# Two-layer convolution kernel: layer 1's first image loaded inside layer 0, image 0 taken out of the loop, outer sampling patches narrowed

## The chip, the cores and the metric

The kernel runs on one core of one Trainium2 chip. Time is device microseconds (us) of one execution; lower is better.

## The reference, cut to what matters

```python
# x: (8, 128, 64, 64) float32
x = x + deform_conv(group_norm(x))        # layer 0
x = x + spectral_conv(group_norm(x))      # layer 1

def deform_conv(x):                       # 3x3 taps, dilation 2, 2 offset groups
    om = grouped_conv(x, offset_w) + offset_b       # offsets and masks
    off, mask = om[offset channels], 2 * sigmoid(om[mask channels])
    # each tap reads x bilinearly at (grid + tap + off), times mask
    val = bilinear_gather(x, py, px) * mask
    return einsum('bgckhw,ogck->bohw', val, weight)

def spectral_conv(x):
    xf = rfft2(x)                         # both halves of the rows kept, 32 columns
    mixed = einsum('bixy,ioxy->boxy', xf, w1 | w2)  # a 128x128 complex matrix per mode
    return irfft2(mixed)
```

All arithmetic is float32. The mixing weights of layer 1 are 268 MB and are read once.

## The kernel before, in words

`build` runs three parts, each a block with its own buffers: layer 0 (`build_l0`), a general version of layer 0 that runs only when an offset is too large (`build_general`, not taken here), and layer 1 (`build_l1`). Layer 0 leaves its result x1 in a scratch tensor in device memory (`x1_scratch`, in the profile's names x_scratch).

**Layer 0** goes through 8 images b of 9 steps t (`TILES`). A step samples one tile of the image: `sample` (L629-652) multiplies, for each of 17 patches j of the padded input (`NPATCH`), four 64x64 blocks of the patch (row half h, offset group d) with a slice of the sampling matrix `samp`: 36 rows (9 taps of 4 rows) by 4 columns, 144 columns in all. Three patches fill one group of a v_ps bank; the banks of a half alternate, so group g+2 waits until group g has been copied to `val`: the upper half by ScalarE (`upper_values`, L336), the lower by VectorE (`lower_values`, L493). In float32 each such product is two weight loads and two matmuls in the trace. The ninth step does nine patches a half of 96 columns. The matrix `samp` comes from VectorE, which computes hat functions of the offsets (`hats`, L511-518) and their outer products (`weights`, L526); TensorE turns them (`turn_weights`, L697) and ScalarE copies them (`weights_turned`, L361). Then `conv` (L712-716) applies the 3x3 weights, and VectorE adds the input band (L578).

Steps 0 and 8 also prepare the next image: `first_step` and `last_step` put the offset convolution (`maps_tap`, L665) between the turns, ScalarE adds the bias (`maps_bias`, L343), TensorE sorts the maps by pixel (L677), and ScalarE copies them (L354, L355). The statistics of image b+2 (`measure`, `moments`, `variance`, `shift` on VectorE, `group_mean` and its kin on TensorE, `root` on GpSimd) and its normalizing (`normalize`, L326, from raw x in `xraw`) follow as well. GpSimd's `centre` (L308) subtracts the means from pixel-major input for the patches; SyncE issues all transfers of layer 0 in program order, each behind its waits.

In front of the loop stand the statistics and maps of image 0, its first turns, and, before the loop's first `sample(0, 0)`, VectorE's statistics of image 1, two sets of hats and one of weights. `all_images` runs images 0 to 5 in a hardware loop and images 6 and 7 unrolled.

**Layer 1**: `spectrum` first takes each image through eight chunks: a transpose (L1314), a copy (L1188), a column transform (L1395), a copy, and VectorE's statistics (L1251). SyncE loads image 0 in three parts at its start (L1165, L1166), then image 1, then four blocks of mixing weights (L1169), and each later image when the one two before it is done (L1162). Then 32 columns of modes are mixed (L1331) with weights that stream through the four-slot `pool4` (L1176). `inverse` transforms back in 64 chunks; VectorE adds x1 (L1483) and GpSimd stores each image in halves (L1463). The statement that issues them is

```python
pool.wait_ge(s_oc, NCH * b + NCH // 2 * (half + 1))
pool.dma_start(out[b, :, part], xr[b % NR][:, part]).then_inc(s_st[b % NR], 16)
```

## Time and profile before

| | us |
|---|---|
| median of 3 runs | 2227.15 |
| lowest, highest | 2222.78, 2230.12 |
| the profiled execution, its own time | 2223.14 |
| its span, first to last instruction | 2221.0 |
| TensorE (PE) busy | 1999.6, 90% |
| VectorE (DVE) busy | 1348.9, 61% |
| ScalarE (ACT) busy | 887.6, 40% |
| GpSimd (POOL) busy | 131.1, 6% |
| mean granted TensorE clock | 0.987 |

The span is 2.1 us shorter than the execution's own time. PE is the matmul unit, PEld its weight loads, SPq the queue of SyncE. A matmul's duration in the trace contains its pipeline, so that matmuls one after the other overlap and a busy TensorE is not at its peak; weight loads show its pace more finely. In a row of a timeline, equal instructions are merged: start, duration of the whole, engine, line, operation, result and operands, count, and in brackets the idle time before it with what ended it ("issue": nothing that the profile shows). Layer 0 ends at about 1362 us of the span, layer 1's first phase at about 1474, the mixing at about 2127.

### The profile page before, as it was taken

How to read it: one execution, taken by the hardware profiler on the slowest of the kernel's cores; microseconds unless marked ns; L12 is line 12 of the kernel's file. 1: busy time of each engine (PE TensorE's matmuls, PEld its weight loads, DVE VectorE, ACT ScalarE, POOL GpSimd, SP SyncE). 2: the span in 40 equal slices, each digit the busy share in tenths (PEclk: the TensorE clock that was granted, in tenths of full speed). 3: DMA queues.
4: the chain of work that ended last, by engine and by line, in shares of the span. 5: the costliest groups of instructions: out<-in, count | busy, mean ns of one | idle time of the engine just before them, and what ended most of it. 6: DMA issues, size and time to landing. Idle time of an engine off the chain costs nothing. (4 is left out here: it accounts for less than half of the span.)

```text
span 2221.0 us, 66836 instructions
## 1 busy us (share of the span) xinstructions
PE 1999.6 (90%) x28053; PEld 1560.8 (70%) x28053; DVE 1348.9 (61%) x2064; ACT 887.6 (40%) x1685; POOL 131.1 (6%) x99
## 2 busy tenths in 40 slices
PE   4799999999999999999999997988887888787798
PEld 1577677677676777676776776976666666666688
DVE  4787687687687687786776862764334343434334
ACT  2454544544544543544644542622222222222243
POOL 3110010100010000010010000000000000000000
PEclk9899999999999999999999998989999999999999
DMA  6254354355254254363343333559999999999988
GB/s 206 77 170 115 93 157 129 84 153 141 71 162 134 71 171 123 82 174 109 102 120 101 88 100 135 232 198 419 416 412 419 414 413 416 417 414 415 413 332 331
DMA packets 122648, 484.65 MB, mean 218 GB/s; under 512 B 14064, under 2 KB 48112, under 8 KB 73200
## 3 DMA queue, kind: packets, MB, share of 16 engines
q1 hardware_dynamic: 120048, 463.52, 59.5%
q0 software_dynamic: 2304, 16.78, 1.8%
q8 instruction: 235, 3.85, 0.7%
q14 instruction: 61, 0.50, 0.1%
HBM read 429.65 MB, written 50.59 MB: 216 GB/s over the span
## 5 line engine op out<-in xcount | busy, mean ns | idle before, releaser
L361 ACT ACTIVATE samp<-turn_ps 128x512 f32<-128x512 f32 x624 | 347.6, 597 | 256.9 <-PE turn_ps L697 256.5
L526 DVE TENSOR_TENSOR outer<-rowh,near 128x768 f32<-128x768 f32 (+1 forms) x464 | 376.7, 872 | 115.2 <-PE turn_ps L697 115.2
L1331 PE MATMUL l_ps<-pool,xin 128*16 128x128 f32 x8192 | 277.6, 277 | 126.4 <-DMA pool<-wspec 120.2
L697 PEld LDWEIGHTS turn_ps<-table_ident,outer 128*128 128x128 f32 x2496 | 286.8, 142 | 148.1 <-issue 109.4
L650 PE MATMUL v_ps<-samp,patch 64*64 64x144 f32 x9248 | 331.5, 286 | 25.6 <-DVE val L493 14.9
L697 PE MATMUL turn_ps<-table_ident,outer 128*128 128x128 f32 x2496 | 343.8, 277 | 7.7 <-ACT samp L361 7.4
L336 ACT ACTIVATE val<-v_ps 128x432 f32<-128x432 f32 (+1 forms) x408 | 203.3, 504 | 367.6 <-PE v_ps L650 363.9
L650 PEld LDWEIGHTS v_ps<-samp,patch 64*64 64x64 f32 x9248 | 278.3, 134 | 82.5 <-issue 79.7
L1331 PEld LDWEIGHTS l_ps<-pool,xin 128*16 128x16 f32 x8192 | 204.9, 97 | 180.6 <-DMA pool<-wspec 150.9
L1243 DVE COPY xin<-l_ps 128x512 f32<-128x512 f32 x128 | 88.6, 692 | 366.9 <-PE l_ps L1331 283.7
L493 DVE COPY val<-v_ps 128x432 f32<-128x432 f32 (+1 forms) x384 | 218.0, 581 | 90.5 <-PE v_ps L650 75.0
L715 PE MATMUL conv_ps<-val,wcs 128*128 128x384 f32 (+1 forms) x768 | 270.5, 434 | 0.0
L712 PE MATMUL conv_ps<-val,wcs 128*128 128x512 f32 x384 | 195.9, 595 | 0.5 <-ACT val L336 0.5
L716 PEld LDWEIGHTS conv_ps<-val,wcs 128*128 128x128 f32 x768 | 145.3, 189 | 62.0
L716 PE MATMUL conv_ps<-val,wcs 128*128 128x128 f32 (+1 forms) x768 | 187.9, 326 | 0.0
L1201 ACT ACTIVATE xin<-l_ps 128x256 f32<-128x256 f32 x128 | 49.0, 383 | 280.5 <-PE l_ps L1367 277.1
L308 POOL TENSOR_TENSOR stage<-xn,mu 128x512 f32<-128x512 f32 x64 | 105.9, 1655 | 891.5 <-issue 566.9
L665 PE MATMUL v_ps<-xpad,wof 64*32 64x512 f32 x2304 | 138.0, 604 | 8.0 <-ACT xpad L326 7.4
L715 PEld LDWEIGHTS conv_ps<-val,wcs 128*128 128x128 f32 x768 | 126.0, 191 | 7.6 <-issue 0.5
L1210 ACT ACTIVATE slots<-l_ps 128x512 f32<-128x512 f32 x64 | 62.7, 1063 | 137.6 <-PE l_ps L1384 137.6
L578 DVE TENSOR_TENSOR band<-conv_ps,band 128x512 f32<-128x512 f32 x64 | 44.2, 691 | 115.4 <-PE conv_ps L716 115.4
L511 DVE TENSOR_TENSOR near<-omt,base 128x1152 f32<-128x1152 f32 x64 | 86.0, 1344 | 21.0 <-ACT omt L354 21.0
(107 smaller groups left out, 1952.1 us busy)
## 6 DMA issues: line engine op xcount, KB each, us to landing
pool<-wspec SPq DMA_DIRECT2D x256, 1024.0 KB, 8.7
patch<-xn_scratch SPq DMA_DIRECT2D x288, 256.0 KB, 4.5
xn<-xq SPq DMA_DIRECT2D x64, 256.0 KB, 4.8
band<-x SPq DMA_DIRECT2D x64, 256.0 KB, 2.7
xn_scratch<-stage SPq DMA_DIRECT2D x64, 256.0 KB, 4.9
x_scratch<-band SPq DMA_DIRECT2D x64, 256.0 KB, 4.7
xin<-x_scratch SPq DMA_DIRECT2D x15, 1024.0 KB, 7.1
xraw<-x SPq DMA_DIRECT2D x7, 2048.0 KB, 8.5
```

The costliest lines, as they stand in the source:

```text
L308: pool.tensor_tensor(stage[c % 4][:], xn[c % 2][:].rearrange("p (a c) -> p a c", c=C), mu[:, None, :].to_broadcast([128, 4, C]), ALU.subtr ...
L336: act.activation(val[t % 2][:, k0:, 0:4, 12 * g:12 * g + n], v_ps[0][g % 2][:, 0:432].rearrange("p (k r c) -> p k r c", r=4, c=12)[:, k0:, ...
L361: act.activation(samp[:, :, 4 * k:4 * k + 4, 2 * (k % 3):2 * (k % 3) + W], turn_ps[bank(i, k)][:].rearrange("p (g r c) -> p g r c", g=DG, ...
L493: dve.tensor_copy(val[t % 2][:, :, 4:8, 12 * g:12 * g + n], v_ps[1][g % 2][:, 0:432].rearrange("p (k r c) -> p k r c", r=4, c=12)[:, :, :, ...
L526: return dve.tensor_tensor(dst, rows[:, :, :, None].to_broadcast([128, n, WIN, WIN]), cols[:, :, None, :].to_broadcast([128, n, WIN, WIN]) ...
L650: ins = pe.matmul(out[:, k0:, 4 * slot:4 * slot + 4], patch[t % 2][64 * h:64 * h + 64, j, CG * d:CG * (d + 1)], samp[64 * h:64 * h + 64, d ...
L665: ins = pe.matmul(off_ps[i][OMP * slot:OMP * (slot + 1), :], wof[CG * g:CG * (g + 1), k, :], xpad[CG * g:CG * (g + 1), at:at + 8, dx:dx + ...
L697: ins = pe.transpose(turn_ps[bank(i, k)][:, 256 * g + 128 * j:256 * g + 128 * j + 128], src, ident[:])
L712: ins = pe.matmul(out, wcs[:, k, :], val[i][:, k, :, cols], start=(k == 0), stop=False)
L715: pe.matmul(out[:, 0:8 - n, :], wcs[:, k, :], val[i][:, k, n:8, cols], start=False, stop=False)
L716: ins = pe.matmul(out[:, 8 - n:8, :], wcs[:, k, :], val[1 - i][:, k, 0:n, cols], start=False, stop=(k == 8))
L1331: ins = pe.matmul(m_ps[n % 2][32 * j:32 * j + 2 * B, q * C:(q + 1) * C], xs[n % 2][:, k, (1 - r) * B:(3 - r) * B], wt[:, k % (NB // 2), r, :],
```

## The change

- Raw x's buffer in layer 0 becomes `first_x`, allocated in front of all three parts and also the first of layer 1's two image buffers. In step 4 of image 7, SyncE waits until the last image has been normalized and loads x1's image 0 into it, in two halves. Layer 1 no longer loads image 0. The general part loads it at its end.
- The last image's result is stored in quarters instead of halves.
- Image 0 stands in front of the loop, which runs over images 1 to 5. Its step 0 is special (`first_of_all`): TensorE samples tile 0 before the statistics of image 1; VectorE copies the sampled values, then does the statistics, then `hats(0, 1)` and `weights(0, 1)`, the bound, `hats` 2 and 3 and `weights(0, 2)`. ScalarE copies the upper values before image 1 is normalized.
- Five float32 matmuls of 512 columns stand behind the first statistics, on a bank that nobody reads then.
- In `first_step` the turn of tap 6 stands ahead of the last tap of the offset convolution, and ScalarE copies it before the bias.
- The outermost patches (j = 0 and j = 16) are multiplied with 8 of their 12 rows in each third of `samp`: 96 columns instead of 144. What is left out is zero or is not read.

```diff

-        xraw = sb("xraw", [128, PIX])
+        xraw = first_x
...
-            with eng.Fori(0, B - 2) as b:
+        def all_images(eng, step, first=None):
+            (first or step)(0, 0, True, True)
+            for t in range(1, TILES):
+                step(0, t, True, True)
+            with eng.Fori(1, B - 2) as b:
                 for t in range(TILES):
                     step(b, t, True, True)
             for t in range(TILES):
...
+                if not prep and t == 4:
+                    sp.wait_ge(s_norm, PRIME + NCH * B)
+                    for i in range(2):
+                        part = slice(PIX // 2 * i, PIX // 2 * (i + 1))
+                        sp.dma_start(first_x[:, part], x1[0, :, part]).then_inc(s_first[i], 16)
...
             def first_step(b):
                 weights_turned(b, 1, range(2))
                 scale_weights(b)
-                weights_turned(b, 1, range(2, 6))
+                weights_turned(b, 1, range(2, 7))
                 maps_bias(b + 1, 0)
-                weights_turned(b, 1, (6, 7))
-                weights_turned(b, 1, (8,))
+                weights_turned(b, 1, range(7, TAPS))
                 for i in range(2):
...
-            first_rows(1)
-            all_images(act, step)
+            def first_of_all(b, t, prep, ahead):
+                upper_values(0, 0)
+                first_rows(1)
+                act.wait_ge(s_smp, sampled(0, 0))
+                first_step(0)
+            all_images(act, step, first_of_all)

...
-            moments(1)
-            variance(1)
-            shift(1)
-            bound(0, 0)
-            hats(0, 1)
-            hats(0, 2)
-            for ky in range(3):
-                weights(0, 1, ky)
-            all_images(dve, step)
+            def first_of_all(b, t, prep, ahead):
+                lower_values(0, 0)
+                moments(1)
+                variance(1)
+                shift(1)
+                hats(0, 1)
+                for ky in range(3):
+                    weights(0, 1, ky)
+                bound(0, 0)
+                for c in (2, 3):
+                    hats(0, c)
+                for ky in range(3):
+                    weights(0, 2, ky)
+            all_images(dve, step, first_of_all)

...
-                            out = v_ps[h][g % 2][CG * d:CG * (d + 1), 0:432].rearrange("p (r c) -> p r c", c=12)
-                            ins = pe.matmul(out[:, k0:, 4 * slot:4 * slot + 4], patch[t % 2][64 * h:64 * h + 64, j, CG * d:CG * (d + 1)],
-                                            samp[64 * h:64 * h + 64, d, k0:, 4 * j:4 * j + 4], start=True, stop=True)
+                            out = v_ps[h][g % 2][CG * d:CG * (d + 1), 0:432].rearrange("p (y r c) -> p y r c", y=3, c=12)
+                            src = samp[64 * h:64 * h + 64, d].rearrange("p (y r) c -> p y r c", y=3)
+                            x0, x1 = 4 * (j == NPATCH - 1), 12 - 4 * (j == 0)
+                            ins = pe.matmul(out[:, k0 // 12:, x0:x1, 4 * slot:4 * slot + 4], patch[t % 2][64 * h:64 * h + 64, j, CG * d:CG * (d + 1)],
+                                            src[:, k0 // 12:, x0:x1, 4 * j:4 * j + 4], start=True, stop=True)

...
+                    if k == 8:
+                        turn_weights(b, 1, 6)
                     maps_tap(b + 1, 0, k)
-                turn_weights(b, 1, 6)
                 turn_weights(b, 1, 7)
                 turn_weights(b, 1, 8)
...
+            for _ in range(5):
+                pe.matmul(conv_ps[:], ident[:], samp[:, 0, 0:8, 0:64], start=True, stop=True)
             maps(0, 0)
             sort_maps(0, 0)
             pe.wait_ge(s_om, PRIME + 2)
             maps(0, 1)
             sort_maps(0, 1)
-            group_mean(1)
-            group_variance(1)
-            spread_mean(1)
             for k in range(TAPS):
                 turn_weights(0, 0, k)
-            all_images(pe, step)

+            def first_of_all(b, t, prep, ahead):
+                sample(0, 0, True)
+                group_mean(1)
+                group_variance(1)
+                spread_mean(1)
+                first_step(0)

+            all_images(pe, step, first_of_all)
             pe.wait_ge(s_fl, 1)
             pe.transpose(x_ps[0:1, 0:128], fcol[:], ident[:]).then_inc(s_flp, 1)
...
-        xin = [sb(f"xin{i}", [128, PIX]) for i in range(2)]
+        xin = [first_x, sb("xin1", [128, PIX])]

...
-            for i in range(2):
-                sp.dma_start(xin[0][:, 1024 * i:1024 * i + 1024], x1[0, :, 1024 * i:1024 * i + 1024]).then_inc(s_first[i], 16)
-            sp.dma_start(xin[0][:, PIX // 2:], x1[0, :, PIX // 2:]).then_inc(s_x[0][1], 16)

...
-                for half in range(2):
-                    part = slice(PIX // 2 * half, PIX // 2 * (half + 1))
-                    pool.wait_ge(s_oc, NCH * b + NCH // 2 * (half + 1))
+                n = 4 if b == B - 1 else 2
+                for i in range(n):
+                    part = slice(PIX // n * i, PIX // n * (i + 1))
+                    pool.wait_ge(s_oc, NCH * b + NCH // n * (i + 1))
-                pool.wait_ge(s_st[i], 32 * len(range(i, B, NR)))
+                pool.wait_ge(s_st[i], 32 * len(range(i, B, NR)) + (32 if i == (B - 1) % NR else 0))

...
```


The order on VectorE in front of the loop, before (the first row is image 1's statistics; L493 is the copy of sampled values of tile 0, behind the loop's branch):

```order
L440 BN_STATS stats<-xraw 128x6 x8
L445 BN_AGGR mv<-stats 128x2
...
L471 TENSOR_TENSOR gs<-gs 128x1
L498 TENSOR_REDUCE fmax<-omt 128x1
L511 TENSOR_TENSOR near<-omt,base 128x1152
...
L518 SCALAR_TENSOR_TENSOR rowh<-near,omt 128x576
...
L526 TENSOR_TENSOR outer<-rowh,near 128x12x64 x2
...
L493 COPY val<-v_ps 128x9x4x12
```

and now:

```order
L456 BN_STATS stats<-first_x 128x6 x8
L461 BN_AGGR mv<-stats 128x2
L509 COPY val<-v_ps 128x9x4x12 x5
L509 COPY val<-v_ps 128x9x4x8
L467 COPY gs<-x_ps 128x1
...
L487 TENSOR_TENSOR gs<-gs 128x1
L527 TENSOR_TENSOR near<-omt,base 128x1152
...
L542 TENSOR_TENSOR outer<-rowh,near 128x12x64 x2
...
L514 TENSOR_REDUCE fmax<-omt 128x1
```

The copies of tile 0 moved from behind two sets of hats and one of weights to a place in front of image 1's statistics; the bound moved behind the weights.

TensorE from the maps of image 0 to the sort in its first step (L722 and L726, now L747 and L751, are image 1's statistics, L697, now L722, the turns, L650, now L675, the sampling), before:

```order
L677 MATMUL v_ps<-select,om 128x108 x8
L722 MATMUL x_ps<-mv,table_group 128x1
L726 MATMUL x_ps<-gs,table_group 128x1
L730 MATMUL x_ps<-diag,ones 128x128
L697 MATMUL turn_ps<-table_ident,outer 128x128 x36
...
L650 MATMUL v_ps<-samp,patch 64x36x4 x12
...
L665 MATMUL v_ps<-xpad,wof 32x512 x24
```

and now:

```order
L702 MATMUL v_ps<-select,om 128x108 x8
L722 MATMUL turn_ps<-table_ident,outer 128x128 x36
L675 MATMUL v_ps<-samp,patch 64x3x8x4 x4
L675 MATMUL v_ps<-samp,patch 64x36x4 x60
L675 MATMUL v_ps<-samp,patch 64x3x8x4 x4
L747 MATMUL x_ps<-mv,table_group 128x1
...
L690 MATMUL v_ps<-xpad,wof 32x512 x16
L722 MATMUL turn_ps<-table_ident,outer 128x128 x4
L690 MATMUL v_ps<-xpad,wof 32x512 x8
L722 MATMUL turn_ps<-table_ident,outer 128x128 x8
L702 MATMUL v_ps<-select,om 128x108 x8
```

The statistics moved behind the sampling of tile 0, one turn moved ahead of the last eight products of the offset convolution, and the first and last four products of a tile became narrower.

SyncE at the start of layer 1, before:

```order
L1165 DMA xin<-x_scratch 128x1024 x2
L1166 DMA xin<-x_scratch 128x2048
L1162 DMA xin<-x_scratch 128x2048 x2
L1169 DMA pool<-wspec 128x2048 x4
```

and in image 7, then at the start of layer 1, now:

```order
L212 DMA band<-x 128x512
L275 DMA first_x<-x_scratch 128x2048 x2
L228 DMA patch<-xn_scratch 32x2048 x4
...
L1198 DMA xin<-x_scratch 128x2048 x2
L1202 DMA pool<-wspec 128x2048 x4
```

Image 0's load moved from the head of layer 1's queue to a place in front of the patches of image 7's tile 7.

## Rows read from the trace of the kernel before

**Rows 1.** Windows by stage: busy us of each engine, clock, DMA share, GB/s.
```profile
101.00:1354.00 1253.00, 1231.44 (x15545) 908.63 (x15544) 922.09 (x1281) 614.04 (x1201) 94.55 (x60) 1.00 0.43 119
...
1474.00:2130.00 656.00, 527.77 (x10200) 438.40 (x10193) 252.12 (x504) 147.54 (x258) 0.00 (x0) 0.99 1.00 412
```

**Rows 2.** Waits of PE: us in total, times, longest us.
```profile
PE l_ps L1331 <- DMA pool<-wspec: 120.2, 130, 2.6
PE v_ps L650 <- DVE val L493: 14.9, 5, 10.6
```

**Rows 3.** Timeline of PE, 16 to 101 us.
```profile
16.52 0.78 PE L730 MATMUL x_ps<-diag,ones 128*128 128x128 f32 x2
...
24.71 10.75 PE L665 MATMUL v_ps<-xpad,wof 64*32 64x512 f32 x144 [7.41 <-ACT xpad L326]
...
38.86 7.99 PE L665 MATMUL v_ps<-xpad,wof 64*32 64x512 f32 x144
...
59.32 7.48 PE L697 MATMUL turn_ps<-table_ident,outer 128*128 128x128 f32 x36
...
80.25 5.22 PE L650 MATMUL v_ps<-samp,patch 64*64 64x144 f32 x88 [10.64 <-DVE val L493]
...
101.12 5.12 PE L650 MATMUL v_ps<-samp,patch 64*64 64x144 f32 x136
```

**Rows 4.** Timeline of DVE, 50 to 80 us.
```profile
50.15 4.83 DVE L440 BATCH_NORM_STATS2 stats<-xraw 128x6 f32<-128x512 f32 x8
...
63.56 0.29 DVE L466 COPY mu<-x_ps 128x128 f32<-128x128 f32 x1 [3.71 <-POOL stage L308]
...
64.82 1.35 DVE L511 TENSOR_TENSOR near<-omt,base 128x1152 f32<-128x1152 f32 x1
...
70.01 1.35 DVE L511 TENSOR_TENSOR near<-omt,base 128x1152 f32<-128x1152 f32 x1
...
74.26 5.36 DVE L526 TENSOR_TENSOR outer<-rowh,near 128x768 f32<-128x768 f32 x7
```

**Rows 5.** Windows, PE alone: us, busy (count), clock, DMA share, GB/s.
```profile
64.00:66.00 2.00, 1.94 (x13) 0.87 0.70 224
...
84.00:86.00 2.00, 2.00 (x38) 0.75 0.05 12
```

**Rows 6.** Timelines of DVE and PEld in tile 2 of image 0, and tile 8 of image 5.
```profile
118.27 0.69 DVE L578 TENSOR_TENSOR band<-conv_ps,band 128x512 f32<-128x512 f32 x1 [1.32 <-PE conv_ps L716]
119.08 1.34 DVE L493 COPY val<-v_ps 128x432 f32<-128x432 f32 x2
119.76 1.46 PEld L650 LDWEIGHTS v_ps<-samp,patch 64*64 64x64 f32 x48 [0.28 <-issue]
...
1033.70 1.03 PEld L650 LDWEIGHTS v_ps<-samp,patch 64*64 64x64 f32 x48 [0.33 <-issue]
```

**Rows 7.** Timelines of ACT and PE at the end of image 0's first step.
```profile
96.70 1.09 PE L697 MATMUL turn_ps<-table_ident,outer 128*128 128x128 f32 x8
96.96 1.26 ACT L343 ACTIVATE om<-v_ps,bof 128x512 f32<-128x512 f32 x2 [2.25 <-PE v_ps L665]
98.77 0.65 PE L697 MATMUL turn_ps<-table_ident,outer 128*128 128x128 f32 x4 [0.97 <-ACT samp L361]
99.26 1.93 PE L677 MATMUL v_ps<-select,om 128*128 128x108 f32 x16
```

**Rows 8.** Timelines of SPq and PE at the start of layer 1.
```profile
1370.19 1.61 SPq L1165 DMA_DIRECT2D xin<-x_scratch  x2
...
1374.13 1.97 PE L1314 MATMUL l_ps<-table_ident,xin 128*128 128x128 f32 x8 [10.97 <-DMA xin<-x_scratch]
...
1398.34 0.66 PE L1314 MATMUL l_ps<-table_ident,xin 128*128 128x128 f32 x4 [1.34 <-DMA xin<-x_scratch]
```

**Rows 9.** The last POOL issue, and DMA issues of 2206 to 2221 us with landing.
```profile
2215.05 0.53 POOL L1463 DMA_DIRECT2D out<-pool  x1 [4.41 <-DVE pool L1483]
...
out<-pool POOLq DMA_DIRECT2D x2, 1024.0 KB, 4.1
```

More of the change, by code:

```diff
@@ L286, in _ @@
                 sp.wait_ge(s_st[i], PRIME + 16 * B * NCH // 2)
+            for i in range(2):
+                sp.wait_ge(s_first[i], 16)
         @block.gpsimd
@@ L893, in _ @@
                 sp.wait_ge(s_st, PRIME + 16 * B)
+                sp.dma_start(first_x[:], x1[0]).then_inc(s_again, 16)
+                sp.wait_ge(s_again, 16)
         @block.gpsimd
@@ L1093, in constants_l1, with build_l1 @@
     return {"c_fw": f(fw), "c_fh": f(fh), "c_ih": f(ih), "c_iw": f(iw)}
-def build_l1(nc, x1, wspec, tables, out, B=8):
+def build_l1(nc, x1, wspec, tables, first_x, s_first, out, B=8):
     with ExitStack() as ctx:
@@ L1103, in build_l1, with spectrum @@
         s_xr = [[sem(f"l1_x{i}{h}") for h in range(2)] for i in range(3)]
-        spectrum(nc, x1, wspec, slots, pool4, tables, s_xr, B)
+        spectrum(nc, x1, wspec, slots, pool4, tables, first_x, s_first, s_xr, B)
         inverse(nc, x1, out, slots, pool4, tables, s_xr, B)
-def spectrum(nc, x1, wspec, slots, pool4, tables, s_xr, B):
+def spectrum(nc, x1, wspec, slots, pool4, tables, first_x, s_first, s_xr, B):
     NK, NB = 4, 16
@@ L1150, in image_loaded @@
         def image_loaded(eng, b, q):
-            if b == 0 and q in (0, 2):
-                eng.wait_ge(s_first[q // 2], 16)
-            elif q % 4 == 0:
-                eng.wait_ge(s_x[b % 2][q // 4], 16 * (b // 2 + (0 if b % 2 == 0 and q == 0 else 1)))
+            if q % 4 == 0:
+                if b == 0:
+                    eng.wait_ge(s_first[q // 4], 16)
+                else:
+                    eng.wait_ge(s_x[b % 2][q // 4], 16 * ((b + 1) // 2))
         @block.sync
```

17 lines of the change are left out of this document (9 added, 8 removed).

## The prediction

> **What bounds the kernel now.** I read four views in this order. First the windows by stage, to see which engine or transfer is full where. In layer 0, 1253 us of the span, TensorE is busy for 1231 us at clock 1.00 and the DMA engines at 0.43 [rows 1]: TensorE sets the pace. In the mixing of layer 1 the DMA engines stand at 1.00 and move 412 GB/s, while TensorE has gaps that end with the arrival of weights, 120.2 us of them [rows 1, 2]: transfers set the pace. So work taken off TensorE counts in layer 0 and in the start and end of layer 1, and nothing in the change touches the mixing. Second, TensorE's waits: those on VectorE's copies of sampled values add up to 14.9 us, and one of them alone is 10.64 us [rows 2, 3]. Third, the timelines around that wait, the end of a first step, the start of layer 1 and the end. Fourth, the clock.
>
> One reading needs care. A sampling matmul's duration hides its pipeline, so I take the pace from the weight loads: 48 loads, six patches, in 1.46 us and then 0.28 us without one [rows 6]. The gap is the copy's: VectorE starts the copy of the first group at 119.08 and is done after half of 1.34 us, about 119.7; the third group starts at 119.76.
>
> **The front: image 0.** The change removes the 10.64 us wait, since VectorE no longer puts two sets of hats and a set of products (70.01 to 79.6) ahead of the copies [rows 3, 4]. I follow the new chain.
> - The five added matmuls are ten passes. Eight concurrent passes of the offset convolution with the same 512 columns took 0.44 us at the high clock (7.99 us for 18 sets) [rows 3]. At half that pace one pass is 0.85 us; from 17.3 us on, where the first statistics end [rows 3], ten are done near 24.7 if the clock rises about 5.6 us after they begin. They lie in the wait that ends at 24.71, so they cost nothing; without that cover they would cost up to 8.5 us. They bring the first 144 products from 10.75 to the 7.99 us of the second 144 [rows 3]: 2.8 us earlier.
> - VectorE's measuring moves from 50.15 to 47.4 [rows 4]. The turns no longer stand behind image 1's statistics. They start near 47.5 instead of 59.32, and nine banks, which took 7.48 us partly at the low clock [rows 3], take about 6.5. Sampling of tile 0 begins at 54.3 and, at the 4.9 us that a tile needs, ends at 59.2.
> - Then come image 1's statistics, with VectorE and TensorE in turns. From the end of measuring at 54.98 to the first turn at 59.32 they took 4.3 us [rows 3, 4]: 63.5. But the copy of the means waits for GpSimd to be done with image 0, and that chain hangs on transfers, not on TensorE: it ended at 63.5 before [rows 4], and will again. So the added matmuls' 2.8 us mostly end here, at GpSimd.
> - Hats for tile 1 start near 64.2 instead of 64.82, since the bound, in between till now, stands behind them; they take 5.2 us as before (to 70.01), and the first two of seven products 1.8 us [rows 4]. TensorE starts the first step at 71.2 instead of at 85.4 (80.25 and its 5.2 us).
> - It has been idle for 8 us by then, and the granted clock is low. Before, it was still rising in the window of 84 to 86 us, some 5 us after the restart [rows 5]. A restart at 24.71 cost 2.8 us, so I charge 2.8.
> - The first step took 15.7 us (85.4 to 101.12) [rows 3]; with 2.8 more, and 0.4 less by the item after next, it ends at 89.3. VectorE meanwhile has the rest of the products, the bound, two sets of hats (4.3 us each) and seven products (5.4 us): 89.7. That is next to no wait, as the first two groups need no copy.
>
> Sum of the front: 101.1 to 89.3, **11.8 us**. Bounds: 9 (each hats set slowed as the one at 64.82) and 14 (clock for nothing).
>
> The first rule weighed here: in 59.32 to 66.8 TensorE did nothing but transposes, and the granted clock rose within it, 0.87 in the window 64 to 66 [rows 3, 5]. The Trainium skill ("TensorE: Matmul & The Clock Gate", Part 4: PE-mode transpose) says that transpose mode does not count as busy for the gate. By it the sampling of tile 0, behind nine banks of turns, would start slow and the front would gain about 2 us less; the row speaks against it.
>
> **Narrower outer patches.** 96 instead of 144 columns for two patches of each of 8 tiles in 8 images, 128 slots of 8 loads. At 144 columns six patches take 1.43 to 1.46 us, 0.24 each. In the ninth tile, which has 96 columns and the same 64x64 weights, six take 1.03 us, 0.172 each [rows 6]. 128 x 0.068 = 8.7 us. Two places lose some. Where VectorE comes late, the first group's share is gone: the waits other than the long one are few (14.9 less 10.64 in four) [rows 2], and I take 0.8 us off. And after the add at 118.27, which ends at 118.96, the copy starts at 119.08; 0.07 us earlier is just free. So **7.9 us**; lower bound 4.3 (last groups alone), upper 10.2 (streaming in full proportion, 0.08 a slot). The ninth tile gets nothing: its narrow block runs beside a wide one.
>
> **The turn ahead of the last tap.** Now turn 8 waits 0.97 us, because ScalarE copies bank 6 after the bias of 1.26 us, and the sort starts at 99.26, 2.56 us after the last tap [rows 7]. In the new order turn 6 costs its 0.5 us before the tap, the bias is ready 0.26 + 1.26 us after it, and the sort starts at 98.85. 0.4 us in each of seven images, one of them counted: **2.4 us** (1.2 to 3.6).
>
> **The loop.** Image 0 in line saves a few register instructions; the five later entries remain. I cost it at nothing.
>
> **Start of layer 1.** SyncE issues at 1370.19 and TensorE starts at 1374.13 [rows 8]. With the image in place it starts at about 1370.5, with 0.3 us left for whatever else the start holds: 3.6 us. The low clock comes in both kernels. Then the 1.34 us wait at 1398.34: image 2 stood behind 8.4 MB, and now stands behind 6.3 MB; 1.1 us of it go. **4.7 us** (2.5 to 5.3). The load in image 7 is 2 MB ahead of four patch loads that have two tiles' time to arrive. Layer 0 takes 1253 us for 71 tiles [rows 1], 17.6 each, so 35 us; 2 MB at 412 GB/s are 5 us. Hidden.
>
> **The last store.** The last issue at 2215.05 moves 0.5 MB instead of 1 MB; at 412 GB/s [rows 1, 9] that is **1.2 us** (0 to 2.5). The quarter before it goes out 2.3 us earlier.
>
> Sum: 11.8 + 7.9 + 2.4 + 4.7 + 1.2 = 28.0 us. The profiled execution took 2223.1 us, so 2195.1 beside it. It lies 4.0 below the median of the runs, 2227.15; against the median the forecast is **2199 us**.
>
> **The rivals.**
> - *Weight loads set the pace of a narrow slot.* For it: loads stand back to back in a group. Against it: the ninth tile's 0.172 us. If 0.24 stays, 7.9 us are gone: 2207. The Trainium skill ("TensorE: Matmul & The Clock Gate", LDWEIGHTS) gives a load its columns divided by 1.2 GHz, 53 ns for 64. Its Part 3 (The mechanism) overlaps loads only across row groups, which makes 0.21 us a slot of eight; by that the sum would have 3.5 us in place of 7.9. The ninth tile is faster than the rule allows.
> - *VectorE becomes the bound in image 0.* It reaches tile 1's copies at 89.7 by my count, after TensorE. If its hats run as slowly as at 64.82 and GpSimd's chain is 2 us later, the front gains 6: 2205.
> - *The head of layer 1 waits for something else*, or the load placed in image 7 holds up its patches and so doesn't do what it is there for: nothing gained of 4.7, 2204.
> - *The weights' stream gets slower*, the one on the other side. first_x now lies ahead of `pool4`, so every weight block lands 16 KB further on in each partition. 656 us run at 412 GB/s [rows 1]; the gain is eaten at 395 GB/s, and at 385, 7% lower, the time would be 2199 + 46 = 2245. For it there is only that addresses move; against it, the same sizes on the same queue.
>
> **How the numbers follow.** Forecast 0.66, weight loads 0.11, VectorE 0.12, head of layer 1 0.07, weights' stream 0.04. The time is the likeliest case's, 2199. The ends of all terms together give gains of 17 to 36 us, 2191 to 2210, and the cases at 2204 to 2207 lie inside; with the scatter of the runs the range is 2190 to 2211. A measurement tells about 0.3%, 6.7 us, from no change. Of the stream's 0.04, half is slower by more than that; 0.01 of it and some mishap of several terms make 0.03 for within; faster 0.95.
>
> **What would show it.** The first sampling of tile 1 in image 0 near 89 us, no wait of 10 us, GpSimd's root at 63 to 64. Weight loads of the outer patches' slots at 0.17 us a slot instead of 0.24. The sort 2.15 us after the last tap, no 0.97 us wait. TensorE 0.3 us behind the start of layer 1's queue. The mixing still near 656 us at 412 GB/s. The prediction is wrong if tile 1 starts after 93 us, if layer 0 behind that point shrinks by less than 5 us, or if the mixing takes other than 650 to 662 us.

## The result, and the profile after

| | before | after |
|---|---|---|
| median of 6 runs, us | 2226.6 | 2208.47 |
| lowest, highest | 2222.78, 2230.12 | 2206.67, 2214.01 |
| the profiled execution, its own time | 2223.14 | 2206.67 |
| its span | 2221.0 | 2204.9 |
| TensorE busy | 1999.6 | 1990.8 |
| mean granted TensorE clock | 0.987 | 0.99 |

The change is faster by 0.7%: ratio 0.9928 with the interval 0.9912 to 0.9945, some 18 us in the medians and 16.1 us in the spans. The forecast was 2199.0 with the range 2190 to 2211. So the time lies inside the range, and 9.5 us above the forecast: of a gain of 28.0 us, 16.1 came in the profiled pair.

The span falls into seven pieces that can be read off one execution, each from the start of a row to the start of the next.

| piece | before | after | gained | forecast |
|---|---|---|---|---|
| start to tile 1 of image 0 | 101.12 | 89.16 | 11.96 | 11.8 |
| to the last tile of layer 0 | 1250.20 | 1251.49 | -1.29 | 10.3 |
| to the first issue of layer 1's queue | 18.87 | 19.08 | -0.21 | |
| layer 1's transforms, to TensorE's first row that reads `slots` | 93.99 | 90.51 | 3.48 | 4.7 |
| mixing, to the first row of the inverse | 663.96 | 662.82 | 1.14 | 0 |
| inverse, to the last store's issue | 86.91 | 86.91 | 0 | 0 |
| from there to the end | 5.95 | 4.93 | 1.02 | 1.2 |

One piece is wrong by 11.6 us: layer 0 behind the front, which was to shrink by 10.3 (7.9 + 2.4) and grew by 1.3. The rest is nearly as forecast.

The **front**, timeline of TensorE (start us, duration, engine, line, operation, operands, count, [idle before <- what ended it]); the rows answer to [rows 3]:

```profile
17.85 6.17 PE L832 MATMUL conv_ps<-samp,table_ident 128*128 128x512 f32 x10
25.48 7.99 PE L690 MATMUL v_ps<-xpad,wof 64*32 64x512 f32 x144 [1.46 <-ACT xpad L337]
...
55.13 5.04 PE L675 MATMUL v_ps<-samp,patch 64*64 64x96 f32 x136 [0.78 <-ACT samp L372]
...
71.64 1.97 PE L722 MATMUL turn_ps<-table_ident,outer 128*128 128x128 f32 x8 [8.28 <-DVE outer L542]
73.54 3.94 PE L690 MATMUL v_ps<-xpad,wof 64*32 64x512 f32 x48
...
78.44 2.82 PE L690 MATMUL v_ps<-xpad,wof 64*32 64x512 f32 x48
...
87.20 2.04 PE L702 MATMUL v_ps<-select,om 128*128 128x108 f32 x16 [0.40 <-ACT om L354]
89.16 1.89 PE L675 MATMUL v_ps<-samp,patch 64*64 64x96 f32 x48
91.27 0.97 PE L675 MATMUL v_ps<-samp,patch 64*64 64x144 f32 x24 [0.22 <-issue]
```

The five added matmuls lie in the wait for the normalized image, the first 144 products run in 7.99 us instead of 10.75, the 10.64 us wait is gone, and TensorE is idle 8.28 us before its first step and then has the low clock (48 products in 3.94 us, the next 48 in 2.82; the granted clock is 0.50 from 72 to 74 us and 1.00 from 76 on).

**Tile 5 of image 0**, timelines of VectorE and TensorE, and two rows of the same place in image 1 (from 307.20). Before, tile 5 waited 0.41 us in image 0 and not at all in image 1:

```profile
145.70 1.29 DVE L456 BATCH_NORM_STATS2 stats<-first_x 128x6 f32<-128x512 f32 x2 [0.74 <-DMA first_x<-x]
...
151.15 6.44 DVE L542 TENSOR_TENSOR outer<-rowh,near 128x768 f32<-128x768 f32 x7
157.51 0.68 DVE L594 TENSOR_TENSOR band<-conv_ps,band 128x512 f32<-128x512 f32 x1
158.11 1.10 DVE L509 COPY val<-v_ps 128x432 f32<-128x432 f32 x2
158.80 1.46 PE L675 MATMUL v_ps<-samp,patch 64*64 64x144 f32 x40 [1.02 <-DVE val L509]
...
307.20 1.29 DVE L456 BATCH_NORM_STATS2 stats<-first_x 128x6 f32<-128x512 f32 x2 [0.63 <-DMA first_x<-x]
...
312.64 6.43 DVE L542 TENSOR_TENSOR outer<-rowh,near 128x768 f32<-128x768 f32 x7
```

VectorE has no idle time between the statistics and the copies that TensorE's third group waits for. The statistics wait for raw x, and the products take 6.4 us, not the 5.36 of [rows 4]; in before they took 6.43 at this place in four of the six images, and here they do in all six.

**The loop's jump back**, into image 2: VectorE's band addition of image 1's last step, its first copies in image 2, and TensorE's sampling there:

```profile
392.33 0.69 DVE L594 TENSOR_TENSOR band<-conv_ps,band 128x512 f32<-128x512 f32 x1 [1.64 <-PE conv_ps L741]
395.75 1.12 DVE L509 COPY val<-v_ps 128x432 f32<-128x432 f32 x2 [2.73 <-issue]
...
392.76 1.62 PE L675 MATMUL v_ps<-samp,patch 64*64 64x96 f32 x48 [0.47 <-issue]
396.46 3.86 PE L675 MATMUL v_ps<-samp,patch 64*64 64x144 f32 x60 [2.08 <-DVE val L509]
```

VectorE stands still for 2.73 us with nothing in the profile that it waits for, and TensorE then waits 2.08 us for its copy. The same comes in images 3 to 5 (2.43, 2.38, 2.49 us; the second is put down to TensorE, which had been done for over a microsecond). Before, the copy at this place followed its sampling:

```profile
406.14 0.69 DVE L578 TENSOR_TENSOR band<-conv_ps,band 128x512 f32<-128x512 f32 x1 [1.64 <-PE conv_ps L716]
407.36 0.61 DVE L493 COPY val<-v_ps 128x432 f32<-128x432 f32 x1 [0.53 <-PE v_ps L650]
```

The trace also holds VectorE's branch itself (duration in ns three times, then first and last start in us; COMPARE_BRANCH jumps back, FUSED_REGOPS is the next instruction of VectorE behind the jump). The changed kernel, then before:

```profile
L180 DVEq COMPARE_BRANCH  x1: 63/63/63, 392.4 to 392.4; - x1
L180 DVEq FUSED_REGOPS  x1: 63/63/63, 395.6 to 395.6; - x1
```
```profile
L176 DVEq COMPARE_BRANCH  x1: 56/56/56, 406.2 to 406.2; - x1
L176 DVEq FUSED_REGOPS  x1: 63/63/63, 406.5 to 406.5; - x1
```

So the standstill lies between the branch and its target, 3.07 us here against 0.24 before, and no copy or semaphore has a part in it. At the four jumps of the changed kernel it is 2.71 to 3.07 us.

**The start of layer 1**, queue of SyncE and TensorE, against [rows 8]:

```profile
1359.73 1.78 SPq L1198 DMA_DIRECT2D xin<-x_scratch  x2
...
1359.77 0.88 PE L1347 MATMUL l_ps<-table_ident,first_x 128*128 128x128 f32 x3 [7.30 <-PEq L878]
1362.50 1.33 PE L1347 MATMUL l_ps<-table_ident,first_x 128*128 128x128 f32 x5 [1.85 <-issue]
```

TensorE starts 0.04 us behind the queue instead of 3.94, and three transposes later stands for 1.85 us on nothing that the profile names. These transposes are TensorE's first work behind another branch, the one over the general part of layer 0, which doesn't run here. (VectorE's own branch there is followed by 2.8 to 3.6 us without an instruction in every kernel, before included.)

**The mixing**, windows by stage: us, busy us (count) of PE, PEld, DVE, ACT, POOL, clock, DMA share, GB/s, and **the end**, the last issue and the issues of 2190 to 2205 us with their landing, against [rows 1, 9]:

```profile
1460.00:2112.00 652.00, 524.69 (x10191) 435.58 (x10180) 251.95 (x504) 145.69 (x256) 0.00 (x0) 0.99 1.01 414
...
2199.97 0.53 POOL L1497 DMA_DIRECT2D out<-pool  x1 [1.75 <-DVE pool L1517]
...
out<-pool POOLq DMA_DIRECT2D x4, 512.0 KB, 3.9
```

### The profile page after: what moved, and what is told of

The parts are those of the page before. It is cut to its first block and busy times, and to the rows that moved or that the text cites. A ratio compares the mean times of both kernels' runs of the same rounds, so it can differ in the third digit from the quotient of the medians.

```text
span 2204.9 us, 66405 instructions
## 1 busy us (share of the span) xinstructions
PE 1990.8 (90%) x28063; PEld 1552.0 (70%) x28063; DVE 1341.9 (61%) x2064; ACT 883.7 (40%) x1685; POOL 126.6 (6%) x101
## 5 line engine op out<-in xcount | busy, mean ns | idle before, releaser
L542 DVE TENSOR_TENSOR outer<-rowh,near 128x768 f32<-128x768 f32 (+1 forms) x464 | 371.0, 860 | 108.8 <-PE turn_ps L722 108.7
L1364 PE MATMUL l_ps<-pool,first_x 128*16 128x128 f32 x8192 | 277.7, 276 | 126.4 <-DMA pool<-wspec 120.1
L722 PEld LDWEIGHTS turn_ps<-table_ident,outer 128*128 128x128 f32 x2496 | 285.4, 141 | 149.7 <-issue 96.6
L722 PE MATMUL turn_ps<-table_ident,outer 128*128 128x128 f32 x2496 | 342.5, 276 | 10.1 <-DVE outer L542 8.3
L675 PE MATMUL v_ps<-samp,patch 64*64 64x144 f32 (+1 forms) x9248 | 320.2, 281 | 27.6 <-DVE val L509 16.7
L1364 PEld LDWEIGHTS l_ps<-pool,first_x 128*16 128x16 f32 x8192 | 204.6, 97 | 180.6 <-DMA pool<-wspec 151.3
L675 PEld LDWEIGHTS v_ps<-samp,patch 64*64 64x64 f32 x9248 | 272.0, 133 | 84.6 <-issue 82.9
L319 POOL TENSOR_TENSOR stage<-xn,mu 128x512 f32<-128x512 f32 x64 | 100.3, 1567 | 889.9 <-issue 632.7
```

The source lines that it names most:

```text
L319: pool.tensor_tensor(stage[c % 4][:], xn[c % 2][:].rearrange("p (a c) -> p a c", c=C), mu[:, None, :].to_broadcast([128, 4, C]), ALU.subtr ...
L542: return dve.tensor_tensor(dst, rows[:, :, :, None].to_broadcast([128, n, WIN, WIN]), cols[:, :, None, :].to_broadcast([128, n, WIN, WIN]) ...
L675: ins = pe.matmul(out[:, k0 // 12:, x0:x1, 4 * slot:4 * slot + 4], patch[t % 2][64 * h:64 * h + 64, j, CG * d:CG * (d + 1)], src[:, k0 // ...
L722: ins = pe.transpose(turn_ps[bank(i, k)][:, 256 * g + 128 * j:256 * g + 128 * j + 128], src, ident[:])
L1364: ins = pe.matmul(m_ps[n % 2][32 * j:32 * j + 2 * B, q * C:(q + 1) * C], xs[n % 2][:, k, (1 - r) * B:(3 - r) * B], wt[:, k % (NB // 2), r, :],
```

## The experiments

Two causes and a rival were on the table for the 11.6 us. **A**: raw x arrives too late for step 4's statistics, so that VectorE is behind at tile 5. **C**: the standstill at the jump hangs on where the loop's instructions lie in VectorE's stream. Their rival: the narrower slots or the new front make VectorE late by themselves. All kernels are the changed kernel with the edit shown. Lengths of a step are from the first sampling of a tile to that of the next; "layer 0 behind the front" is the second piece of the table.

### Raw x one step earlier

```diff
-                if ahead and t == 3:
+                if ahead and t == 2:
                     load_x(b + 2)
```

> The changed kernel with one edit: raw x of image b+2 is asked for at the end of SyncE's step 2 instead of step 3. Theory A (the narrower patches move VectorE's measuring in step 4 onto a transfer that lands too late, and VectorE has no slack in that step): the waits of the statistics on the x transfer (0.2 to 1.1 us in six images) vanish, the waits of tile 5's sampling on VectorE fall from 0.5 to 1.4 us to at most 0.9, and the time falls by 2 to 5 us. Theory B (the wait in tile 5 is GpSimd's work slowing VectorE's products, whatever the transfer does): the transfer's waits vanish, tile 5 still waits about as long, the time falls by less than 1 us. The late copies at the loop's jumps stay in both.

Measured: 2203.34 (2201.37 to 2205.65), ratio to before 0.9904 (0.9887 to 0.992). No statistics wait for x. VectorE's two rows in image 1 (before the edit 307.20 and 312.64):

```profile
306.33 1.28 DVE L456 BATCH_NORM_STATS2 stats<-first_x 128x6 f32<-128x512 f32 x2
...
311.76 5.36 DVE L542 TENSOR_TENSOR outer<-rowh,near 128x768 f32<-128x768 f32 x7
```

Tile 5 takes 16.59 to 16.73 us instead of 17.03 to 17.94, layer 0 behind the front 1245.54 us, 5.95 less. The standstill at the jump stays (2.73, 2.50, 2.51 and 2.47 us). A holds, and is worth 5 to 6 us: 5.1 in the medians, where 2 to 5 were expected. Some of that existed before the change: tile 5 stood 1.85 us over the quiet tiles in six images then, 6.12 now. The products lose their extra microsecond too in four images of six. GpSimd's subtraction, which runs beside them (from 315.68 in image 1), took 1.71 us where they took 6.43, and 2.91 us (from 315.34) where they took 5.36: of the two, one is slowed. That holds in all 36 steps 4 of before, the changed kernel, this one, the two with 64 instructions added below and the one with the old front: either the products take 5.36 or 5.37 us and the subtraction 2.20 us or more, or 6.43 or 6.44 and 2.11 or less. Both count for tile 5. In the changed kernel its wait is the statistics' wait for x plus 0.27 or 0.28 us in every image, all with slow products; with products of 5.36 us a wait for x of 0.24 (64 added) left 0.11 us, and one of 0.34 (old front) nothing. Slow products alone, as here in images 3 and 4, leave 0.19.

### 64 instructions that do nothing, ahead of VectorE's loop

```diff
             keep_scale(0)
+            for _ in range(64):
+                dve.sem_inc(s_pass, 1)
             hats(0, 0)
```

> The changed kernel with 64 semaphore instructions added on VectorE in its idle 18 us before the first hats, so that the loop's body lies elsewhere in its instruction stream. Theory C (the 2.4 to 2.7 us without a cause ahead of VectorE's first copy at three of the loop's jumps are instruction fetch, and depend on where the body's start lies): these gaps change clearly, to 0.5 us or to something else than 2.4 to 2.7, and the time moves by up to 7 us. Rival D (they come from the new order around the jump, such as semaphores or the rest of image 0): they stay at 2.4 to 2.7 and the time is the same within 1 us.

Measured: 2202.85 (2200.65 to 2204.44), 0.9896 (0.988 to 0.9913). Work was added and 5.6 us went. Step 0 of images 2 to 5 takes 21.1, 21.2, 21.03 and 21.3 us; it took 23.88, 22.47, 22.11 and 22.44 in the changed kernel and 20.85 to 21.34 before. From VectorE's branch to its next instruction it takes 0.20 to 0.25 us. Tile 5's waits stay (up to 1.46 us). Layer 0 behind the front is 1244.35 us, 7.1 less. C holds.

### The outer patches wide again

```diff
-                            x0, x1 = 4 * (j == NPATCH - 1), 12 - 4 * (j == 0)
+                            x0, x1 = 0, 12
```

> The changed kernel with the outer patches at 144 columns again. If the narrowing is worth 0.16 us a tile and costs nothing elsewhere, the time rises by 10 us. If, by theory A, part of it is given back in tile 5's sampling, the quiet tiles take 16.74 instead of 16.59 us, tile 5's waits fall to those of the kernel before (0 to 0.9 us), and the time rises by 4 to 7 us. The gaps at the loop's jumps stay by theory C (the body on VectorE is the same), and vanish if they came with the narrowing.

Measured: 2218.56 (2213.42 to 2222.68, 9 runs), 0.9969 (0.9959 to 0.998). Quiet tiles are 16.75 us again instead of 16.59. Tile 5 still waits for VectorE in five images of six (up to 1.03 us) and step 0 still takes 22.4 to 22.95, with 2.75 to 2.99 us behind the branch. So the standstill doesn't come from the narrow slots, and the rival falls there. For tile 5 it isn't settled: over the quiet tiles it stands 3.4 us here, 1.85 in before and 6.12 in the changed kernel, but 3.7 and 3.6 in the narrow kernels with 64 instructions and with the old front. One execution of each doesn't tell the narrow slots' share from scatter. In the profiled pair the narrowing is worth 6.7 us of layer 0 (1258.20 to 1251.49); the medians say 10, with 9 us between this kernel's own runs.

### The front as it was

```diff
-            (first or step)(0, 0, True, True)
-            for t in range(1, TILES):
-                step(0, t, True, True)
-            with eng.Fori(1, B - 2) as b:
+            with eng.Fori(0, B - 2) as b:
...
+            moments(1)
+            variance(1)
+            shift(1)
+            bound(0, 0)
+            hats(0, 1)
+            hats(0, 2)
+            for ky in range(3):
+                weights(0, 1, ky)
             all_images(dve, step)
```

(and likewise on TensorE and ScalarE)

> The changed kernel with image 0 back in the loop and the old order in front of it; the five added matmuls stay. Tile 1 of image 0 starts near 100 us instead of 89.16, a loss of 9 to 12 us in front. If the late copies at the loop's jumps belong to the new place of the loop (theory C), they are gone, which gives back 5 to 9 us, and the time is only 2 to 6 us above the changed kernel's. If they don't belong to it, the time is 9 to 12 us above it.

Measured: 2210.95 (2210.05 to 2214.9), 0.9939 (0.9921 to 0.9957). Tile 1 starts at 99.83, behind a wait of 14.54 us; TensorE's earlier maps only lengthened it. The standstill is gone (step 0 of images 2 to 5: 21.52, 20.99, 21.54, 21.26) and layer 0 behind the front takes 1245.79 us. So the new front gives 10.7 us up to tile 1 and takes 5.7 back later. Another 1.6 us go at the start of layer 1 (88.89 us here, 90.51 in the changed kernel), where this one has no standstill. What is left is 2.5 us in the medians, the front's net worth in the changed kernel. That explains how a front that went as forecast moved the time so little.

### Both repairs

```diff
-                if ahead and t == 3:
+                if ahead and t == 2:
...
+            for _ in range(64):
+                dve.sem_inc(s_pass, 1)
```

> The changed kernel with both edits: the earlier load of raw x and the 64 semaphore instructions on VectorE. If the two losses are separate (waits in tile 5's sampling, 3 to 5 us; gaps at the loop's jumps, 5 to 7 us), the gains add: 9 to 12 us below the changed kernel, near 2198 us, step 0 of the loop's images at 21.1 us and all of tile 5 at 16.6. If they overlap, as slack that one makes is used by the other, the time stays at 2202 to 2203.

Measured: 2196.91 (2195.41 to 2198.02), 0.9872 (0.9855 to 0.9888), **the best version: 11.6 us below the change and 27.6 below the median of before in the runs beside it, 2224.52**. The two gains add. Layer 0 behind the front takes 1239.45 us, 12.0 less than in the changed kernel and 10.75 less than before; the forecast was 10.3 less. The jump into image 2, VectorE:

```profile
392.19 0.69 DVE L594 TENSOR_TENSOR band<-conv_ps,band 128x512 f32<-128x512 f32 x1 [1.64 <-PE conv_ps L743]
393.80 1.34 DVE L509 COPY val<-v_ps 128x432 f32<-128x432 f32 x2 [0.92 <-PE v_ps L677]
```

The copy waits for its sampling again. The profile lists DMA queues of kind instruction. In the windows around this jump (before 404 to 408 us, the changed kernel 391 to 396, this one 390 to 395; queue: packets, MB, share) stand, in that order:

```profile
q8 instruction: 1, 0.02, 1.6%
q14 instruction: 2, 0.02, 1.4%
```
```profile
q8 instruction: 1, 0.02, 1.2%
q14 instruction: 1, 0.01, 0.4%
```
```profile
q8 instruction: 1, 0.02, 1.3%
```

In the changed kernel q14's packet comes in the half microsecond from 393.5, inside VectorE's 2.73 us; in before its first comes in that from 404.0, while VectorE waits for the convolution (1.64 us, ends at 406.14), and costs nothing. With the added instructions there is none. Over the whole span q14 has 61 packets in before, the changed kernel, the one with early x, the wide one and the one with the old front, and 42 in those with 64 instructions added. So the packets alone don't make a standstill. What differs is when they come: at all twelve jumps of the three kernels that stand still (the changed one, early x, wide patches) q14's first packet comes 1.00 to 1.29 us behind VectorE's branch, and at all ten of before and the old front 1.95 to 2.26 us ahead of it, with 0.23 to 0.27 us from the branch to the next instruction. The kernels with instructions added have none within 4 us of a jump back.

### Half as many added instructions

```diff
-            for _ in range(64):
+            for _ in range(32):
```

> The kernel with the early load of raw x and 32 added instructions on VectorE instead of 64. If only the place of the body's start against the fetched blocks matters, the gap at the loop's jumps is either the 2.4 to 2.7 us of no padding or the 0.5 us of 64, and the same at all four jumps; if the gap comes from something that varies by execution, it differs from jump to jump.

Measured, one run: 2198.33. q14 has 43 packets, VectorE's branch is followed within 0.23 to 0.29 us at all four jumps, step 0 of images 2 to 5 is 20.75 to 21.37 and layer 0 behind the front 1238.58. 32 do what 64 do. The mixing took 3 us longer in this run (658.59 us instead of 655.45 from its first matmul to the inverse), and that hid the gain; it was run once, and why stays open.

### The same on TensorE

```diff
+            for _ in range(64):
+                pe.sem_inc(s_pass_pe, 1)
             pe.wait_ge(s_const, 16 * NCONST)
```

(at the head of TensorE's stream, on top of both repairs)

> The kernel with both edits, and 64 semaphore instructions more at the start of TensorE's stream, where it is idle for 14 us. Theory F (the stall of 1.9 to 2.1 us after three transposes at the head of layer 1 is TensorE's own instruction fetch and depends on where the code lies; it was absent where TensorE's stream was shorter by the five added matmuls): the stall is gone or at another place, the first phase of layer 1 is 1 to 2 us shorter, and the time is at 2195 to 2196. Rival (it belongs to ScalarE's table load or to the weights' transfer): it stays after the third transpose, and the time is the same within 0.5 us.

Measured: 2203.3 (2202.31 to 2205.97), 0.9896 (0.9879 to 0.9912): 6.4 us slower than with both repairs alone, 8.1 in the spans, where 2195 to 2196 us were expected. TensorE at the same jump:

```profile
393.32 0.89 PE L677 MATMUL v_ps<-samp,patch 64*64 64x96 f32 x24 [0.28 <-issue]
396.16 1.23 PE L677 MATMUL v_ps<-samp,patch 64*64 64x144 f32 x24 [1.95 <-issue]
```

Now TensorE itself stands still in its first sampling behind the jump, 1.95, 1.92, 2.12 and 2.21 us in images 2 to 5, and step 0 takes 22.64 to 23.88 us, though VectorE is on time. At the head of layer 1 the opposite happened: all eight transposes run in a piece.

```profile
1360.26 1.94 PE L1351 MATMUL l_ps<-table_ident,first_x 128*128 128x128 f32 x8 [7.48 <-PEq L882]
```

and the transforms end 89.28 us behind the queue's first issue, 2.7 less than with both repairs alone. So both standstills move with the number of instructions ahead of them on the engine that stands.

### Without the five added matmuls

```diff
-            for _ in range(5):
-                pe.matmul(conv_ps[:], ident[:], samp[:, 0, 0:8, 0:64], start=True, stop=True)
```

(with both repairs, as in the four that follow)

> That kernel (both edits) without the five added matmuls. The maps of image 0 take 10.75 us again for their first half and everything up to the turns is 2.8 us later. If GpSimd's chain (its last centring of image 0 near 63.5 us) sets image 1's statistics, tile 1 starts only 1 to 2.5 us later than with them; if TensorE's chain does, the full 2.8 us.

Measured, one run: 2198.8. The first 144 products take 10.62 us instead of 8.01, tile 1 starts at 91.64 instead of 90.23. Of 2.6 us 1.4 arrive against that execution; VectorE's copy of the means comes 1.97 us later (65.81 against 63.84). But tile 1's start scatters: in six kernels with the five matmuls, the earlier x and 32 or 64 instructions added on VectorE alone, it lies between 88.67 and 90.28. So the matmuls give 1.4 to 3.0 us there, and whether GpSimd's chain keeps back a part isn't shown. At the head of layer 1:

```profile
1352.06 1.94 PE L1347 MATMUL l_ps<-table_ident,first_x 128*128 128x128 f32 x8 [7.27 <-PEq L878]
```

The standstill of 2.13 us is gone here as well, by five matmuls fewer on TensorE; the transforms take 89.59 us instead of 91.97. So a standstill of about the matmuls' gain at the front came with them at the head of layer 1.

### Layer 1 loads its first image itself

```diff
-                if not prep and t == 4:
-                    sp.wait_ge(s_norm, PRIME + NCH * B)
...
+            for i in range(2):
+                part = slice(PIX // 2 * i, PIX // 2 * (i + 1))
+                sp.dma_start(first_x[:, part], x1[0, :, part]).then_inc(s_first[i], 16)
             load(1)
```

> That kernel (both edits) with layer 1 loading image 0 itself again, in two halves of 1 MB, and no load in layer 0's last image. Theory E (of the 3.9 us that TensorE's start in layer 1 moved forward, 1.85 us came back as a stall without a cause after three transposes, an instruction fetch that had run under the transfer's wait): TensorE starts 4.5 to 6 us after SyncE's first issue (two 1 MB halves, where it was 3.9 us with half a MB), there is no stall inside the first transposes, and the end of the first phase is 3 to 5.5 us later. If the stall is part of the transfer of the next image, it stays. The last image's steps are as long with and without the load in them (within 0.1 us).

Measured, one run: 2199.95. TensorE starts 4.99 us behind the issue at 1350.14:

```profile
1355.13 1.97 PE L1345 MATMUL l_ps<-table_ident,first_x 128*128 128x128 f32 x8 [12.48 <-DMA first_x<-x_scratch]
```

and without a standstill, so that the transforms take 93.66 us instead of 91.97: the early load is worth 1.7 us beside a standstill of 2.13, less than the 3 to 5.5 expected. Other kernels with both repairs and the same head take 90.23 to 91.90, so it may be up to 3.4; without a standstill it would be about 4 (89.28 and 89.59 in the two kernels above). Steps 2 to 6 of image 7 are the same with and without the load (16.65 or 16.66): it is hidden there, as forecast.

### Turn 6 behind the last tap again

```diff
-                    if k == 8:
-                        turn_weights(b, 1, 6)
                     maps_tap(b + 1, 0, k)
+                turn_weights(b, 1, 6)
                 turn_weights(b, 1, 7)
```

(ScalarE's copies moved accordingly)

> That kernel (both edits) with the turn of tap 6 behind the last tap again. The wait of 0.97 us on ScalarE's copy comes back in each first step and step 0 of images 1 to 6 is 0.4 us longer; together 2.5 to 3 us. If the wait before the sort (0.4 to 0.5 us) only took its place, step 0 is the same within 0.1 us.

Measured, one run: 2195.55. Step 0 of images 1 to 6 sums to 126.4 us, against 125.9 with the edit; in image 6, which lies outside the loop and scatters least, it is 20.42 against 20.29. The sum says little, since it lies between 124.5 and 125.9 in four kernels with the edit and both repairs. Image 6 shows 20.28 or 20.29 in all of those, so the edit is worth 0.13 us an image, 0.9 in seven, and not the 0.4 an image expected.

### The last image in halves

```diff
-                n = 4 if b == B - 1 else 2
+                n = 2
```

> The kernel with both edits and the last image stored in halves again. Between the last issue and the end of the span lie 5.95 us with a 1 MB half and 4.93 us with a quarter: 1.0 us longer. If the end is a fixed cost of a transfer's completion, less than 0.3 us.

Measured, one run: 2199.55. From the last issue to the end 5.97 us instead of 4.86, where before had 5.95: the quarters give 1.1 us.

### Wide patches beside both repairs

```diff
-                            x0, x1 = 4 * (j == NPATCH - 1), 12 - 4 * (j == 0)
+                            x0, x1 = 0, 12
```

> The kernel with both edits and the outer patches at 144 columns again. With the waits of tile 5 and the gaps at the jumps out of the way the narrowing shows alone: 0.16 us in each of 63 tiles, so that layer 0 ends 9 to 10 us later behind tile 1 of image 0. If part of the narrowing only moved waits, less than 7 us.

Measured, one run: 2203.84. Layer 0 behind the front takes 1248.96 us, 9.5 more. 1.4 of these are one step of image 7 (20.22 us against 18.82), which comes in these two lengths in kernels that do the same there, by the clock after a wait of 2.3 us; it is left out. So narrowing gives **8.1 us** once VectorE is not late; beside three other kernels with both repairs, image 7's step taken out likewise, it is 8.4 to 9.0. A full tile of 16.75 us gains 0.16, that is 0.08 a slot, tile 1 half of that, and the ninth tile nothing.

## Why the prediction was right or wrong

- **The front, 11.8: right, 11.96**, with luck in the last digit, as tile 1's start scatters from 88.67 to 90.75 over seven kernels with this front. TensorE started its first step at 71.64 (forecast 71.2), had been idle 8.28 us (8), and lost some 2 us to the low clock (2.8 charged). That GpSimd's chain holds back most of the added matmuls' gain isn't borne out: VectorE's copy of the means starts at 63.98 (forecast 63.5) with no wait for GpSimd in front of it, and without the matmuls tile 1 came 1.4 to 3.0 us later. "VectorE becomes the bound in image 0" didn't come: tile 1's copies cost nothing to speak of. The windows of 50 to 54 and 55 to 60 us show clock 1.00, the first with turns alone. By the Trainium skill ("TensorE: Matmul & The Clock Gate", Part 4: PE-mode transpose) these don't count as busy; the 136 products behind them took 5.04 us, with nothing of the slow start that this would give.
- **Narrower patches: the sum was right and the place of loss wrong.** "128 x 0.068", less 0.8, was 7.9; the wide kernel beside both repairs shows 8.1 to 9.0. That is two errors against each other: a full tile gains 0.08 a slot, the upper bound's price, and tile 1 half of it. The rival that weight loads set the pace is out, and so is the 0.21 us a slot that the prediction worked out from the Trainium skill ("TensorE: Matmul & The Clock Gate", LDWEIGHTS): 0.08 less than 0.24 is 0.16. But "Two places lose some" was read from waits as they were. Step 4 on VectorE was full: in three of six images of before its copy was already late. I took the waits of before for a fixed loss. But their cause, a transfer issued one step ahead with 9.1 us to land, takes the more the faster TensorE gets to it. With the products slowed beside GpSimd's subtraction it took 4.3 us more than in before; by the other kernels that still load x late (3.4 to 3.7 us over the quiet tiles against 6.12) some 2.5 of these may be this execution's scatter.
- **The turn, 2.4: wrong, 0.13 an image, 0.9 in seven.** The 0.97 us of wait on ScalarE are gone, as forecast. But now the sort waits itself, 0.40 to 0.49 us for `om`, and the forecast had no term for that: from the start of the last 48 products of the offset convolution to the next sampling image 6 takes 6.96 us instead of 7.09.
- **"The loop ... I cost it at nothing": wrong, and the largest step.** Step 0 of images 2 to 5 grew by 6.8 us in all. The edit moved the loop's body in VectorE's stream, and the jump back took 2.71 to 3.07 us from the branch to its target instead of 0.24, of which a standstill of 2.38 to 2.73 us showed ahead of the copy. I had counted the instructions that the edit takes away; what counted was where it put the rest.
- **The start of layer 1, 4.7: 3.5.** The transfer's 3.9 us and the 1.34 us wait both went as forecast. "0.3 us left for whatever else the start holds" was the fault: behind the third transpose there was a standstill of 1.85 us. While the trace showed the engine waiting for data, nothing told what it would meet next; the bound of 2.5 to 5.3 held it.
- **The last store, 1.2: 1.0 to 1.1. The mixing, 0: 1.1**, from 655.86 to 654.73 us at 414 GB/s; kernels with the same mixing lie between 654.3 and 658.6, so this is scatter. The rival on the other side is out.

Of the conditions that were to prove the prediction wrong, one came true: layer 0 behind tile 1 did not shrink. By that sign the mechanism forecast for layer 0 was wrong, though the time lies in the range. The range held by luck: it reached 2211 because the low ends of all terms and the scatter were added up, and what happened was none of these but two losses, 6.8 and 4.3 us, that no term held. The 16.1 us of the profiled pair are even less than the 17 that all low ends together gave.

What stays open: that the standstills are instructions being fetched. They move with the number of instructions ahead of them, on VectorE and on TensorE; on VectorE they lie between a branch and its target, and come exactly where a packet of an instruction queue follows the branch instead of preceding it. Fetching fits all of that, but no run shows which engine q14 serves or what decides when its packet comes. On TensorE no difference in the packets was found to go with them.

## What to carry to other kernels

When an edit changes how many instructions stand ahead of a hardware loop, look at the first instructions behind the jump back in the new trace: idle time there that ends with "issue" is a cost of position, the start of the branch and of the instruction behind it says whether the engine waits there, and a few dozen empty instructions ahead of the loop tell it from a real wait within one run. A wait that is small now on an engine with no slack behind a transfer is not a constant: work taken off the pacing engine goes into it until the transfer is issued earlier, so make it earlier in the same change. Judge a front or a head by the whole time and not by its own piece alone: here the new front gained 10.7 us in its own piece and 2.5 in the whole time.

## What the runs showed of the hardware that was not expected

- A standstill of 2.38 to 2.73 us on VectorE, or 1.92 to 2.21 us on TensorE, behind a loop's jump back, and one of 1.69 to 2.13 us on TensorE three transposes behind the branch over the general part, each gone or brought by five matmuls or 32 to 64 empty instructions far ahead.
- From VectorE's branch at the loop's end to the instruction that it jumps to: 2.71 to 3.07 us at twelve jumps of three kernels, 0.20 to 0.29 at all jumps of the eleven others. In the first the packet of the instruction queue q14 follows the branch by 1.00 to 1.29 us; in the others it precedes it by 1.95 us or more, or there is none.
- Seven products on VectorE take 5.36 us beside a subtraction on GpSimd of 2.20 to 3.07 us, or 6.43 beside one of 1.27 to 2.11 us: one of the two engines is slowed each time, in 36 steps of six kernels. In one image the two cases lay less than 1 us apart in their starts; what decides isn't shown.
- The same step of image 7 takes 18.82 or 20.23 us in one kernel or another after the same 2.3 us wait, by the clock behind it: 88 products in 3.11 us at a granted clock of 1.00 (changed kernel), or in 4.52 at 0.54 and 0.61 in the first two stretches of 2 us (64 instructions added).
